# Node-major batch norm, per-edge arrays in pieces, and a reordered start in a two-network graph kernel

### Which function is being tuned?

```python
# 3125 nodes, 103125 edges, NS 16 scalars, NV 4 vectors, 8 relations
rhat = edge_vec / (norm(edge_vec) + 1e-12);  sh1 = rhat * sqrt(3)
w = relu(edge_attr @ w1 + b1) @ w2 + b2                 # fc0: wa 16x16, wb 16x4 per edge
x = node_attr[dst]
msg_s = einsum('ei,eij->ej', x, wa) / 4
msg_v = einsum('ei,eij,ec->ejc', x, wb, sh1) / 4
out = seg_mean(concat(msg_s, msg_v), src)               # mean over the edges of a node
s0 = bn_scalar(out[:, :16]);  v0 = out[:, 16:] / sqrt(mean(v0**2) + EPS) * gv
w = ...                                                 # fc1
msg = (einsum('ei,eij->ej', s0[dst], wa) + einsum('eic,ec,eij->ej', v0[dst], sh1, wb) / sqrt(3)) / sqrt(20)
x = layernorm(x + bn_scalar(seg_mean(msg, src)))
# then two relational layers: out = x @ root + bias + sum_r mean_r(x[src]) @ W[r]; relu between
x = layernorm(x + two_relational_layers(x))
```

### What was edited?

1. Between stages 1 and 2, TensorE turns the sums to nodes on the partitions first (98 x 32 nodes x 28 features), and VectorE norms there and writes straight into the table rows. ScalarE copies the relation counts and the wide reciprocals.
2. The 128 x 6464 one-hots are made in 8 pieces each, those of stage 4 spread over the first turn of stage 3. The source windows are made before the wait for the last scatter of stage 1, the target windows inside stage 2 after group 1.
3. The first group's products and sums stand ahead of the unit edge vectors; loads have semaphores of their own and another order.
4. The first relational products use 8 PSUM banks in turn, not 4.

```diff
-            for t, s in ((dst_i, dst), (src_i, src), (typ_i, typ)):
-                eng.dma_start(t[:, :], s).then_inc(s_edge, 16)
+            eng.dma_start(dst_i[:, :], dst).then_inc(s_dst, 16)
+            eng.dma_start(src_i[:, :], src).then_inc(s_src, 16)
             eng.dma_start(vec_s, vec).then_inc(s_vec, 16)
+            eng.dma_start(typ_i[:, :], typ).then_inc(s_typ, 16)
...
@@ TensorE
-            for half in range(2):
-                last = mm(PS[0:M1, HP + half, 0:LO8], k(Q_CNT, M1, M1), acc[0:M1, half * LO8:(half + 1) * LO8],
-                          start=True, stop=True)
+            for c in range(C4):
+                last = nc.tensor.transpose(NODES_T[:, c * P:c * P + M1], acc[0:M1, c * CH:(c + 1) * CH], k(Q_ID, M1, M1))
+            done(last)
+            eng.wait_ge(s_node, 5)
+            for c in range(C16):
+                last = nc.tensor.transpose(PS[0:CH, HP + 1, c * P:(c + 1) * P], cdt[:, c * CH:(c + 1) * CH], k(Q_ID, P))
             done(last)
             eng.wait_ge(s_node, NODE_SUM1)
-            done(mm(PS[0:M1, 5, 0:1], k(Q_SUM, M1, M1), st[0:M1, 0:1], start=True, stop=True))
+            done(mm(PS[0:CH, 6, 0:FN], k(Q_ONE, CH, CH), nst[:, 0:FN], start=True, stop=True))
...
-                if n >= 4:
-                    eng.wait_ge(s_yact if n % 2 else s_ysb, n // 2 - 1)
+                if n >= 8:
+                    eng.wait_ge(s_yact if n % 2 else s_ysb, n // 2 - 3)
@@ ScalarE
-            root(M1, NODE_VAR1)
+            eng.wait_ge(s_pe, 2)
+            for c in range(C16):
+                last = act(r2c[:, c], PS[0:CH, HP + 1, c * P:(c + 1) * P].rearrange("p (h f) -> p h f", h=16), ACT.Copy)
+            last.then_inc(s_cnt, 1)
+            eng.wait_ge(s_node, NODE_COUNTS)
+            act(cnt_wide, cnt[:, :].rearrange("p (h c) -> p c h", h=8).unsqueeze(3).broadcast_to([CH, C8, 8, NS]), ACT.Copy)\
+                .then_inc(s_wide, 1)
+            eng.wait_ge(s_node, NODE_VAR1)
+            act(nst[:, 0:NS + NV], nst[:, 0:NS + NV], ACT.Sqrt).then_inc(s_act, 1)
 
             act(shf, shf, ACT.Copy, scale=3.0 ** -0.5).then_inc(s_rt, 1)
 
+            eng.wait_ge(s_pe, 5)
+            act(rec[:, 0:LO8], PS[:, HP, 0:LO8], ACT.Copy).then_inc(s_recd, 1)
+            eng.wait_ge(s_cnt, 1)
             eng.wait_ge(s_node, NODE_ROWS1)
             eng.dma_start(row_d.rearrange("(q p) f -> p q f", p=CH), r2[:, :, :]).then_inc(s_tab, 16)
@@ VectorE
+            def onehots8(to, numbers, piece, done):
+                n = TILES // PIECES
+                at = slice(piece * n, (piece + 1) * n)
+                v.tensor_tensor(to[:, at, :], k16[:, K_IOTA:K_IOTA + 8].unsqueeze(1).broadcast_to([P, n, 8]),
+                                numbers[:, at].unsqueeze(2).broadcast_to([P, n, 8]), ALU.is_equal).then_inc(done, 1)
+
+            def later_arrays():
+
+                for piece in range(PIECES):
+                    onehots8(as8, s_hi8, piece, s_as)
+                for piece in range(PIECES):
+                    onehots8(tsel, typ_f, piece, s_rest)
...
+            products1(0, 0, 1)
+            sums1(0, 0)
+            unit_vectors()
             ring_groups(eng, pass1)
             finish(0)
+            source_windows()
...
+            link(v.tensor_scalar(by_c, nt[:, :, :, F1 - 1], 1.0, None, ALU.max))
+            link(v.reciprocal(cnt[:, :], cnt[:, :]))
+            link(v.tensor_scalar(lnm[:, :], cnt[:, :], NS ** -0.5, None, ALU.mult))
+            link(v.tensor_tensor(r2[:, :, 0:FN].rearrange("p (h c) f -> p c h f", h=4), nt[:, :, :, 0:FN],
+                                 lnm[:, :].rearrange("p (h c) -> p c h", h=4).unsqueeze(3).broadcast_to([CH, C4, 4, FN]),
+                                 ALU.mult))
+            clear_last(FN)
+            link(v.tensor_reduce(nst[:, 0:FN], r2[:, :, 0:FN].rearrange("p q f -> p f q"), AX, ALU.add))
...
+            link(v.tensor_tensor(x0, x0, nst[:, FN:FN + NS].unsqueeze(1).broadcast_to(wide), ALU.subtract))
+            clear_last(NS)
+            link(v.tensor_tensor(squares.rearrange("p f q -> p q f"), r2[:, :, 0:FN], r2[:, :, 0:FN], ALU.mult))
+            link(v.tensor_reduce(nst[:, 0:FN], squares, AX, ALU.add))
...
+            link(v.tensor_tensor(x0, x0, nst[:, 0:NS].unsqueeze(1).broadcast_to(wide), ALU.mult))
+            link(v.tensor_tensor(xv0, xv0, nst[:, NS:NS + NV].unsqueeze(1).unsqueeze(3).broadcast_to([CH, NQ, NV, 3]), ALU.mult))
+            link(v.tensor_tensor(x0, x0, bn0_s[:, NS + NV:2 * NS + NV].unsqueeze(1).broadcast_to(wide), ALU.add))
-            for c in range(C4):
-                link(v.tensor_copy(r2v[:, c], PS[0:CH, c // 4, (c % 4) * M1:(c % 4 + 1) * M1]
-                                   .rearrange("p (h f) -> p h f", h=4)[:, :, 0:F1 - 1]))
-            for c in range(C16):
-                link(v.tensor_copy(r2c[:, c], PS[0:CH, 2, c * P:(c + 1) * P].rearrange("p (h f) -> p h f", h=16)))
...
-            ring_pipelined(eng, pass2)
+            ring_pipelined(eng, pass2, target_windows)
...
-            target_windows()
...
-                    if first(t, 1) and m == 1:
-                        target_block_onehots()
+                    if first(t, 1):
+                        for piece in range(m - 1, m if m < TURN3 - 1 else PIECES):
+                            onehots8(at8, d_hi8, piece, s_at)
```

More of the change, by code:

```diff
@@ L34 @@
 TURN = 4
+PIECES = 8
 TURNS = (GROUPS - 2) // TURN
@@ L42 @@
 assert (GROUPS - 2) % RING == 0 and TURN3 * TURNS3 == GROUPS - 2 and TURN3 % TURN == 0
+assert TILES % PIECES == 0 and NREL == 8
 assert STEPS * 2 * GROUP >= EDGES and NODES < NPAD and PADS <= CH
 K_IOTA, K_H29, K_H32, K_H16, K_END = 0, LO4, LO4 + M1, LO4 + M1 + P, LO4 + M1 + 2 * P
-Q_ID, Q_CNT, Q_SUM, Q_SQ, Q_B0, Q_B1, Q_S16 = 0, P, P + M1, P + 2 * M1, P + 3 * M1, 2 * P + 3 * M1, 3 * P + 3 * M1
-Q_PAD4 = 4 * P + 3 * M1
-Q_ISS, Q_PAD8, Q_KEY4, Q_HI4 = Q_PAD4 + 1, Q_PAD4 + 2, Q_PAD4 + 3, Q_PAD4 + 3 + LO4 // KEYS
+Q_ID, Q_ONE, Q_S16 = 0, P, 2 * P
+Q_PAD4, Q_PAD8, Q_KEY4, Q_HI4 = 3 * P, 3 * P + 1, 3 * P + 2, 3 * P + 2 + LO4 // KEYS
 Q_KEY8, Q_HI8 = Q_HI4 + 1, Q_HI4 + 1 + C8
@@ L146, in gnn_kernel @@
         r2 = sb("r2", [CH, NQ, FT])
+        FN = NS + 3 * NV
+        cnt, nst = sb("cnt", [CH, NQ]), sb("nst", [CH, FN + NS])
+        squares = prod[0:CH, :, :].rearrange("p a n -> p (a n)")[:, 0:FN * NQ].rearrange("p (f q) -> p f q", q=NQ)
+        cnt_wide = sq[0:CH, 0:C8 * P].rearrange("p (c h f) -> p c h f", c=C8, h=8)
+        pair_of = lambda n: 4 * (1 - n // 4 % 2) + n % 4
         xr = sb("xr", [CH, C8, 8 * NS])
@@ L278, in _ @@
         def _(eng):
-            for t, s in ((dst_i, dst), (src_i, src), (typ_i, typ)):
-                eng.dma_start(t[:, :], s).then_inc(s_edge, 16)
+            eng.dma_start(dst_i[:, :], dst).then_inc(s_dst, 16)
+            eng.dma_start(src_i[:, :], src).then_inc(s_src, 16)
             eng.dma_start(vec_s, vec).then_inc(s_vec, 16)
-            for t, s in ((k16, cst16), (w1_s, w1), (fcb_s, fcb), (w2a_s[0:HROWS], w2a),
-                         (w2a_s[H1AT:H1AT + HROWS], w2a), (w2b_s[0:HROWS], w2b),
-                         (w2b_s[H1AT:H1AT + HROWS], w2b)):
+            eng.dma_start(typ_i[:, :], typ).then_inc(s_typ, 16)
+            for t, s in ((w1_s, w1), (fcb_s, fcb), (w2a_s[0:HROWS], w2a), (w2a_s[H1AT:H1AT + HROWS], w2a), (k16, cst16)):
                 eng.dma_start(t[:, :], s).then_inc(s_small, 16)
@@ L290, in load_late @@
                     eng.dma_start(t[:, :], s).then_inc(s_late, 16)
+                for at in (0, H1AT):
+                    eng.dma_start(w2b_s[at:at + HROWS, :], w2b).then_inc(s_w2b, 16)
                 xv = x.rearrange("(h c p) f -> c p h f", c=C8, p=CH)
@@ L495, in _ @@
             eng.wait_ge(s_node, 3)
-            for half in range(2):
-                last = mm(PS[0:M1, HP + half, 0:LO8], k(Q_CNT, M1, M1), acc[0:M1, half * LO8:(half + 1) * LO8],
-                          start=True, stop=True)
+            for c in range(C4):
[4 more added lines that the diff above has]
+                last = nc.tensor.transpose(PS[0:CH, HP + 1, c * P:(c + 1) * P], cdt[:, c * CH:(c + 1) * CH], k(Q_ID, P))
             done(last)
             eng.wait_ge(s_node, NODE_SUM1)
-            done(mm(PS[0:M1, 5, 0:1], k(Q_SUM, M1, M1), st[0:M1, 0:1], start=True, stop=True))
+            done(mm(PS[0:CH, 6, 0:FN], k(Q_ONE, CH, CH), nst[:, 0:FN], start=True, stop=True))
             eng.wait_ge(s_node, NODE_SQ1)
[L503 to L509, removed]
-            for c in range(C4):
-                last = nc.tensor.transpose(PS[0:CH, c // 4, (c % 4) * M1:(c % 4 + 1) * M1],
-                                           acc[0:M1, c * CH:(c + 1) * CH], k(Q_ID, M1, M1))
-            for c in range(C16):
-                last = nc.tensor.transpose(PS[0:CH, 2, c * P:(c + 1) * P], cdt[:, c * CH:(c + 1) * CH], k(Q_ID, P))
+            done(mm(PS[0:CH, 7, 0:FN], k(Q_ONE, CH, CH), nst[:, 0:FN], start=True, stop=True))
+            eng.wait_ge(s_wide, 1)
+            for c in range(C8):
```

(106 more changed lines are left out.)

53 lines of the change are left out of this document (26 added, 27 removed).

### What did one profiled run look like?

How to read it: one execution, slowest core, us unless ns; L and a number is a source line. 1 busy time by engine, 2 the same in 40 slices (tenths; PEclk the granted TensorE clock), 3 DMA queues, 4 the chain that set the end, 5 groups by cost and what they waited for, 6 DMA issues and landing times.

```text
span 4163.5 us, 87597 instructions
## 1 busy us (share of the span) xinstructions
PE 3675.4 (88%) x22310; PEld 2241.8 (54%) x22310; DVE 3655.0 (88%) x10286; ACT 3148.9 (76%) x7705; POOL 2952.6 (71%) x2940
## 2 busy tenths in 40 slices
PE   7999999999995777777776689999999988889887
PEld 5777777777774333333333345555555544445444
DVE  8999999999998999999999887788877768887886
ACT  7999999999994888888888644555554457777775
POOL 6666666666663777777777477777777757777775
PEclk9999999999997989999999889999999999999999
DMA  3222222222221222222222211111111111111111
GB/s 70 45 44 44 46 45 44 44 46 45 44 44 32 40 41 40 41 41 40 40 41 41 41 38 19 19 19 19 18 18 19 16 32 23 23 22 23 22 23 16
DMA packets 221439, 142.89 MB, mean 34 GB/s; under 512 B 74632, under 2 KB 220622, under 8 KB 221262
## 3 DMA queue, kind: packets, MB, share of 16 engines
q0 software_dynamic: 93824, 38.28, 11.5%
q1 hardware_dynamic: 92096, 77.15, 6.8%
q10 hardware_dynamic: 35470, 26.95, 2.3%
HBM read 109.98 MB, written 32.15 MB: 34 GB/s over the span
## 4 chain that ended last, share of the span: by engine, by line
PE 36%; POOL 33%; issue 13%; DVE 11%; DMA 6%; DVEq 1%; ACT 0%; SPq 0%; POOLq 0%; ACTq 0%
POOL rows L387 33%; PE PS L434 20%; PE PS L461 6%; DMA rows<-row_d,ysb 4%; PE PS L654 3%; DVE prod L1053 2%; PE PS L450 2%; PE PS L578 2%; PE PS L439 2%; DMA rows<-y_d,cidx_i 1%; DVE stk L1037 1%; DVE ysb L1284 1%; DVE ysb L1294 1%; DVE prod L1237 1%; DVE msg L1169 1%
## 5 line engine op out<-in xcount | busy, mean ns | idle before, releaser
L387 POOL DMA_INDIRECT rows<-y_d,cidx_i x1316 | 1311.0, 996 | 473.2 <-issue 394.9
L434 PE MATMUL PS<-low,stk 128*116 128x392 bf16 (+1 forms) x7272 | 1405.6, 342 | 270.9 <-DVE stk L1037 270.4
L434 PEld LDWEIGHTS PS<-low,stk 128*116 128x116 bf16 (+1 forms) x7272 | 816.4, 123 | 723.2 <-DVE stk L1037 373.0
L387 POOL DMA_INDIRECT rows<-in_x,ysb x808 | 852.9, 1056 | 403.8 <-DVE prod L1053 211.7
L387 POOL DMA_INDIRECT rows<-row_d,ysb x808 | 785.7, 972 | 311.0 <-issue 218.2
L1053 DVE TENSOR_TENSOR prod<-PS,rows 128x640 f32<-128x640 f32 x808 | 626.1, 816 | 16.8 <-PE PS L461 0.8
L1037 DVE TENSOR_TENSOR stk<-high,part 128x464 bf16<-128x464 bf16 (+1 forms) x1212 | 460.7, 407 | 0.2
L719 ACT ACTIVATE ldist<-k,s_lo 128x392 bf16<-128x392 f16 x808 | 436.0, 610 | 31.2 <-DVE ysb L988 22.4
L600 PE MATMUL PS<-low,stk 128*128 128x392 bf16 x2448 | 423.3, 331 | 19.4 <-DVE stk L1294 19.3
L600 PE MATMUL PS<-ysb 128*128 128x392 bf16 x2400 | 411.6, 330 | 3.7 <-DVE ysb L1294 3.7
L578 PE MATMUL PS<-sh,s_hi 112*128 112x512 bf16 (+1 forms) x900 | 295.1, 383 | 88.2 <-DVE sh L1216 88.1
(11 more groups left out here) (194 smaller groups left out, 6353.2 us busy)
## 6 DMA issues: line engine op xcount, KB each, us to landing
hid_d<-hids ACTq DMA_DIRECT2D x404, 64.0 KB
hids<-hid_d SPq DMA_DIRECT2D x202, 128.0 KB
attr<-in_attr SPq DMA_DIRECT2D x202, 112.0 KB
rows<-y_d,cidx_i POOLq DMA_INDIRECT x1316, 2.4
rows<-in_x,ysb POOLq DMA_INDIRECT x808
rows<-row_d,ysb POOLq DMA_INDIRECT x808
hi_r<-srow_d SPq DMA_DIRECT2D x75, 128.0 KB, 3.0
key_r<-srow_d SPq DMA_DIRECT2D x50, 112.0 KB, 2.9
```

Of the source, the lines that this page charges most:

```text
L387: eng.indirect_dma_start(rows[r][:, u * (width + room) + room:(u + 1) * (width + room)], None, table, bass.IndirectOffsetOnAxis(idx[:, g * ...
L434: last = mm(PS[0:cols, ACC + half, 0:LO8], stk[b][:, part_, u * cols:(u + 1) * cols], low[b][:, u, half * LO8:(half + 1) * LO8], start=Fal ...
```

### How long did it take before?

| | us |
|---|---|
| median of 3 runs | 4173.87 |
| profiled execution, its own time | 4165.36 |
| profiled execution, span | 4163.5 |
| TensorE busy in the span | 3675.4 (88%) |
| VectorE | 3655.0 (88%) |
| ScalarE | 3148.9 (76%) |
| GpSimd | 2952.6 (71%) |
| last scatter of stage 1 ends, first gather of stage 2 starts | 1292.7, 1325.34 |
| last scatter of stage 2 ends, first gather of stage 3 starts | about 2370.9, 2402.20 |

### What was expected?

The prediction took GpSimd's gathers to pace stage 2 and sought time only at the seams: 10 + 6 + 7 + 2.5, about 26 us, off 4174 gives 4148 us, range 4136 to 4162.

### Faster or slower?

The edit hardly moved the run time (-0.33%).

The changed kernel takes 4154.53 us (median of 7 runs, 4152.55 to 4159.1); the kernel before, timed beside it, 4169.48 us (7 runs, 4166.28 to 4175.26). The ratio is 0.9967, 95% interval 0.9958 to 0.9977: 14 us, or 0.33%, faster (15.0 us by the two medians). The forecast was 4148 us and 26 us of gain, so the time lies in its range and the gain is a little over half of it.

The account below looks back on a forecast made before the run.

Parts of the forecast that it names:

- Stage 2 ends earlier by what its gathers start earlier: Stage 2: GpSimd sets the pace, 799 gathers at 1.27 us each, so earlier gathers end the stage equally earlier.
- The batch norm gains 10 us: Seam of stages 1 and 2: serial steps from copy of the sums to table store fall from 25.3 to 15 us.
- In pieces GpSimd gets in between, 6 us more: After the table store: one-hots in pieces let gathers through, and source windows move to an idle wait; 6 us gained.
- The slack of VectorE in stage 2 absorbs the target windows: Stage 2: some 8 us of VectorE target windows move in, absorbed by some 66 us of slack.
- The start of stage 3 gains 7 us, 2 of them by the eight banks: Start of stage 3: windows and 6.88 us one-hot leave the path, eight banks save about 2 us; 7 us estimated.
- The start of stage 1 gains 2.5 us: Start of stage 1: products no longer wait for edge vectors, hiding 3 us of products and sums; 2.5 us estimated.
- The way to end slower: Stage 2: VectorE bursts slow about 800 gathers by 0.06 us each, losing 48 us, giving 4196 us; slower: 0.04.

### Why the time fell by half of what was forecast

The main cause of the gain is the shorter batch norm between stages 1 and 2, a serial chain that stage 2 waits for. With nodes on the partitions it takes 15.75 us from the copy of the sums to the store of the table, instead of 25.3. The reciprocal of 784 elements per partition (5.05 us) becomes one of 32 (0.35 us), because a node's count is now one number. Ten turned copies (3.05 us) and one of reciprocals (0.57 us) leave VectorE. And VectorE no longer stands 3.16 us waiting for TensorE to turn the finished rows, as TensorE turns the sums at the beginning, beside work on the counts. Part of this is paid back: the passes over the data have 896 elements per partition instead of 784 and take up to 1.72 us instead of 0.98.

With the batch norm alone changed the kernel was at 0.9986 of the one before (0.9976 to 0.9996), with all but it at 0.9984 (0.9975 to 0.9993), with everything at 0.9967. So the batch norm is worth 6 to 7 us of 14, each figure uncertain by some 4 us. The rest comes from the start of stage 1 and the start of stage 3, less what was lost inside stage 2. The time, 4154.5 us, lies in the forecast range of 4136 to 4162 because the range was wide; the gain of 14 to 15 us is not the forecast 26, and two steps failed outright.

- *Stage 2 ends earlier by what its gathers start earlier.* Right, to within 1 to 2 us. With one-hots that held the first gather longer, the fifth gather started 14.8 us later and the last one 14.5 us later than in the changed kernel. With a wait after each one-hot piece the fifth started 5.1 us earlier and the last 4.3. With the batch norm alone changed a lead of 6.5 us became 4.9.
- *The batch norm gains 10 us.* Right at its place, 9.5 us. By the timed ratios 6 to 7 us of it reach the end; whether the difference is more than their uncertainty is open.
- *In pieces GpSimd gets in between, 6 us more.* Wrong, 0. This is the first step that failed. Pieces issued without a wait held the first gather 8.66 us, to the end of the run, and from the table's store to the fifth gather it stayed at 20.2 us (20.3 before). With a wait after each piece the first gather took 0.94 us and the same stretch 14.5 us. I had taken the end of a piece for an opening; here it was one only when VectorE paused after it. I had also set the 6.49 us of a held gather against 1.27 us from start to start, where 0.94 us is the duration of a free one.
- *The slack of VectorE in stage 2 absorbs the target windows.* Wrong, 3 us. I priced the move by VectorE's slack, which is real, although the stage goes at GpSimd's pace. What counts is what the operations do to the gathers beside them: four took 3.05 us too long. From the fifth to the last gather stage 2 took 1021.9 to 1022.3 us in three kernels with the windows inside, and 1019.0 and 1019.1 us in two with the windows outside. The kernel before took 1017.45 us there; the other 1.5 us of the loss are not the windows' and stay open. With the windows put back ahead of stage 3 the kernel was at 0.9962 (0.9948 to 0.9976), so the move won nothing.
- *The start of stage 3 gains 7 us, 2 of them by the eight banks.* Too much by the banks: they brought nothing, since the first gather waits for 3.1 MB of stores, whose last landed 13.4 us after the first was issued with four banks and 14 us with eight, although the products were ready 4.7 us sooner. The rest is right: from the copy of the turned layer-norm rows to the first scatter of stage 3 it took 33.1 us in both kernels with the old order and 27.1 to 27.7 us in four with the new one, 5.4 to 6.0 us less. How much of it is left at the end of stage 3 the traces cannot say. From first gather to first gather of the next stage, stage 3 took 963.4 and 970.0 us with the old code in two kernels, and 959.0 to 967.4 us with the new code in six, two of them with the windows put back ahead of it.
- *The start of stage 1 gains 2.5 us.* 3.3 us between the two traces, but with a spread as large: the copy of the sums starts at 1288.6 to 1291.5 us in the six kernels with the new start and at 1293.0 and 1293.8 us in the two with the old one. The later of these two has the loads in their new order, so no gain by the order of the loads is shown.
- *The way to end slower,* all gathers of stage 2 slower by 0.06 us, did not come; those beside the windows were slower, and the whole stage by 4.8 us, not 48.

Added up between the two traces: 3.3 us at the start, 9.5 in the batch norm, 0.1 at the one-hots, 4.8 lost in stage 2 and 4.5 won from there to the start of stage 4 make 12.6 us, of 13.0 by which the spans differ, instead of 26. The single terms are good to some 2 us, the last one less.

A rule of the Trainium skill bears on both misses. The page "SBUF — State Buffer" of the Trainium skill, section "Who interferes with whom", says that VectorE and GpSimd share a pair of SBUF ports as an exclusive lock, that an instruction with two inputs in SBUF contends there with GpSimd's reads, and that a DMA issued by GpSimd can be starved of port time for making its descriptors. The traces agree in that the gathers stretched and VectorE did not: eight pieces took 7.38 us with no gather beside them and 7.37 us with one. They do not show the lock itself. If it is the lock, it was not passed on at the end of each short instruction of a dense run (8.66 us held by pieces with two inputs, 22.16 us by operations with one). The same section of the Trainium skill infers why a DMA issued by GpSimd did not stall beside `tensor_tensor`; for the indexed gathers here the measurement decides otherwise, 6.49 us held beside one.

### What carries over to other kernels?

Price an operation that moves into a stage by what it does to the engine that sets the pace, not by the idle time of the engine that runs it. Cutting a long VectorE operation into pieces brought nothing to the gathers beside it until VectorE paused between the pieces; one wait on its own semaphore after each did it, for about 0.1 us each. Between stages, look for steps of the serial chain that a layout makes short or takes away: here the reciprocal and the turned copies went, which outweighed passes that became longer.

### What did the hardware show that was not expected?

- In the changed kernel the held gather ended 0.8 us after the last operation of the dense run (1321.56 against 1320.75), not after the piece beside which it had started. Whole operations of 6.9 us let a gather through at their end, 0.8 us behind it, although the next operation had already started. The eight pieces of 0.92 us beside the held gather let none through. Why the size matters is open.
- Which operations hold gathers is open. Dense stretches of stage 2 with PSUM inputs and reductions leave most of them at 0.94 us. Whole comparisons of two arrays do not, nor did comparisons of one f32 array with a constant that write every eighth bf16 element, which took 1.81 us for 808 elements.
- A reduction over nodes at a stride of 36 elements took 1.72 us where one over contiguous values of the same 98x896 took 1.09, and the multiplication that writes transposed 1.68 where another of that size, from PSUM, took 1.09.
